# Order of the quantized copies and spacing of the normalized tiles in a layer-norm, attention and ternary FFN kernel

**Profiler page.** How to read it: one execution, slowest core, us unless ns; L and a number is a source line. 1 busy time by engine, 2 the same in 40 slices (tenths; PEclk the granted TensorE clock), 3 DMA queues, 4 the chain that set the end, 5 groups by cost and what they waited for, 6 DMA issues and landing times.

```text
span 2487.1 us, 38200 instructions; the slowest of 8 cores (2474.5 to 2487.1 us)
## 1 busy us (share of the span) xinstructions
PE 2422.4 (97%) x12960; PEld 1196.1 (48%) x12960; DVE 1533.5 (62%) x2697; ACT 1102.5 (44%) x1048; POOL 417.6 (17%) x524
## 2 busy tenths in 40 slices
PE   5987999999999999999999999999999999999999
PEld 3543455555555555555555444444444444444444
DVE  4455266666665666665666565677765577776834
ACT  4654233333333333457777533444543444443400
POOL 0000100000000000000000011454533444540100
PEclk9998999999999999999999999999999999999999
DMA  9745756646565647845654468655459955459999
GB/s 228 202 144 147 187 108 120 126 100 123 111 118 88 127 100 150 196 113 82 126 117 79 81 120 158 127 90 87 85 96 151 152 87 92 85 92 235 230 249 286
DMA packets 264717, 335.50 MB, mean 135 GB/s; under 512 B 162896, under 2 KB 195664, under 8 KB 261328
## 3 DMA queue, kind: packets, MB, share of 16 engines
q0 software_dynamic: 48512, 171.99, 39.3%
q1 hardware_dynamic: 212560, 135.89, 22.6%
q10 hardware_dynamic: 3456, 25.17, 3.0%
HBM read 358.15 MB, written 71.31 MB: 173 GB/s over the span
## 4 chain that ended last, share of the span: by engine, by line
PE 81%; DMA 8%; DVE 5%; issue 3%; ACT 3%; SPq 1%; DVEq 0%; ACTq 0%; POOL 0%; POOLq 0%
PE sc L612 13%; PE pa L464 13%; PE pa L460 10%; PE sc L661 9%; PE pa L612 5%; PE pav L531 4%; PE sc L487 4%; PE pa L661 3%; DMA out<-AR 3%; PE pa L552 3%; PE sc L464 3%; PE pav L612 3%; PE pa L569 3%; PE sc L460 3%; PE pav L494 2%
## 5 line engine op out<-in xcount | busy, mean ns | idle before, releaser
L1214 ACT ACTIVATE AR<-AR 128x2048 f16<-128x2048 bf16 (+1 forms) x200 | 362.9, 1840 | 182.8 <-DMA AR<-wd 155.8
L464 PE MATMUL pa<-AR 128*128 128x512 bf16 x1536 | 356.6, 379 | 0.0
L612 PE MATMUL sc<-AR 128*128 128x512 f16 x1552 | 341.5, 379 | 0.0
L811 DVE CUSTOM_DVE_ANT_0 sc<-sc,MASK 128x1920 f32<-128x1920 f32 x128 | 276.8, 2162 | 72.3 <-PE sc L487 71.6
L1204 ACT COPY AR<-pav 128x1024 bf16<-128x1024 bf16 x95 | 96.2, 1012 | 480.5 <-PE pav L494 480.5
L1195 ACT ACTIVATE AR<-sc,smx 128x2176 bf16<-128x2176 f32 x128 | 266.1, 2079 | 10.3 <-DVE smx L814 6.7
L460 PE MATMUL pa<-AR 128*128 128x512 bf16 x1152 | 268.4, 379 | 0.0
L661 PE MATMUL sc<-AR 128*128 128x512 f16 x1120 | 255.9, 381 | 5.5 <-ACT SIL L1286 4.7
L612 PEld LDWEIGHTS sc<-AR 128*128 128x128 f16 x1552 | 151.8, 98 | 183.2
L464 PEld LDWEIGHTS pa<-AR 128*128 128x128 bf16 x1536 | 142.4, 98 | 150.0
L661 PEld LDWEIGHTS sc<-AR 128*128 128x128 f16 x1120 | 110.0, 98 | 139.6 <-issue 9.1
(11 more groups left out here) (145 smaller groups left out, 3161.1 us busy)
## 6 DMA issues: line engine op xcount, KB each, us to landing
AR<-wg POOLq DMA_DIRECT2D x64, 512.0 KB, 5.3
AR<-wu POOLq DMA_DIRECT2D x64, 512.0 KB, 5.4
AR<-wd POOLq DMA_DIRECT2D x40, 512.0 KB, 8.3
AR<-x_tm ACTq DMA_DIRECT2D x16, 1024.0 KB, 7.2
d_v<-AR SPq DMA_DIRECT2D x24, 512.0 KB, 5.9
d_k<-AR SPq DMA_DIRECT2D x24, 512.0 KB, 6.9
AR<-d_k POOLq DMA_DIRECT2D x16, 768.0 KB, 7.5
AR<-d_v POOLq DMA_DIRECT2D x16, 768.0 KB, 5.4
```

Source lines behind the costliest of these rows:

```text
L464: mm = e.matmul(bank, AR[:, w0:w0 + 128], tokens(0, b if kind == "k" else 4 + b, k), start=(k == 0), stop=(k == DC - 1))
L612: mm = e.matmul(BANK[BANK_OF[use]], f16(w0 + k * 128, 128), a[:, k], start=(k == 0), stop=(k == 7))
L811: chain(e.tensor_tensor_reduce(SC[:, 128:2048], SC[:, 128:2048], MASK[:, 128 * t + 128:128 * t + 2048], -SCALE, 3e38, ALU.add, ALU.min, sm ...
L1214: e.sign(f16(w0, cols), AR[:, w0:w0 + cols]).then_inc(s_sign, 1)
```

**Timings so far.**

| what | value |
|---|---|
| time, three runs | 2492.63, 2496.13, 2660.07 us |
| profiled execution, its time | 2488.62 us |
| profiled execution, its span | 2487.1 us (cores 2474.5 to 2487.1) |
| PE busy over the span | 2422.4 us, 97% |
| DVE, ACT, POOL busy | 62%, 44%, 17% |
| PE busy in 150 to 175 us, granted clock | 22.62 of 25 us, 0.93 |
| PE busy in 225 to 250 us, granted clock | 24.10 of 25 us, 0.93 |

**Reference program.**

```python
def rms_norm(x, eps=1e-8):
    mean = jnp.mean(x, axis=-1, keepdims=True)
    var = jnp.var(x, axis=-1, keepdims=True)
    return (x - mean) / jnp.sqrt(var + eps)

def activation_quant(x):
    s = 127.0 / jnp.max(jnp.abs(x), axis=-1, keepdims=True)
    return jnp.clip(jnp.round(s * x), -128, 127) / s

def ternary_matmul(x, w):
    return jnp.matmul(x, jnp.sign(w).T)

# x: (2, 4096, 2048); 16 heads of 128; window of 2048 keys; FFN width 8192
xn = layernorm(x)
q, k, v = xn @ Wq, xn @ Wk, xn @ Wv            # split in heads
attn = softmax(windowed_causal(q @ k.T) / sqrt(128))
s = (attn @ v) @ Wo
xq = activation_quant(rms_norm(xn))
p = silu(ternary_matmul(xq, W_g)) * ternary_matmul(xq, W_u)
g = silu(ternary_matmul(p, W_d))
out = x + s * g
```

**Modification.** On VectorE, an own tile is rounded ahead of the next tile's scales and of the statistics of the tile after that. On ScalarE, the quantized copy of tile i is made in turn i, not in turn i+1, after the turn's evictions; normalizing tile i+1 follows it, and the load of x for tile i+3 is issued right after the eviction of tile i's transposes. SyncE issues the transposing DMA of tile i in turn i, and the store of tile i-1 ahead of it. Tiles 8 to 15 come every 1.5 units in place of every 2, own tiles at the units of `OWN_AT`, every 2.5 on average (the last at 42, as before). The four loads of the first query weights each wait for a load of x two tiles later.

```diff
--- before.py
+++ after.py
@@ -114,11 +114,16 @@
          ("k", 3): 144, ("q", 3): 168, ("v", 3): 192}
 
 OT0 = 16
+OWN_AT = (25, 28, 30, 33, 35, 38, 40, 42)
 
 
 def tile_at(i):
 
-    return max(0, 2 * i - 4)
+    if i < 8:
+        return max(0, 2 * i - 4)
+    if i < OT0:
+        return 12 + (3 * (i - 8) + 1) // 2
+    return OWN_AT[i - OT0]
 
 
 def evicted_after(i):
@@ -774,12 +779,12 @@
             statistics(1)
             scales(0)
             for i in range(CT):
+                if i >= OT0:
+                    rounding(i)
                 if i + 1 < CT:
                     scales(i + 1)
                 if i + 2 < CT:
                     statistics(i + 2)
-                if i >= OT0:
-                    rounding(i)
 
             def evict(u):
                 b = u // 4
@@ -1152,10 +1157,15 @@
 
                 if i >= 2:
                     evict_xn(i)
+                if OT0 <= i < CT - 3:
+
+                    e.wait_ge(s_xn, i + 1)
+                    e.wait_ge(s_xc, i - OT0 + 1)
+                    load_x(i + 3)
                 if 2 <= i <= 6:
 
                     roots(i + 1)
-                if i + 1 < CT:
+                if i + 1 < CT and i < OT0:
                     normalize(i + 1)
                 if i < 2:
                     evict_xn(i)
@@ -1168,19 +1178,12 @@
                 if i + 1 < OT0:
                     e.wait_ge(s_xn, i + 2)
                     load_x(i + 4)
+                if i >= OT0:
+                    quantized(i)
+                    if i + 1 < CT:
+                        normalize(i + 1)
                 if i == 0 or 6 <= i < CT - 2:
                     roots(i + 2)
-                if i > OT0:
-                    quantized(i - 1)
-                if OT0 <= i < CT - 3:
-
-                    e.wait_ge(s_xn, i + 1)
-                    e.wait_ge(s_xc, i - OT0 + 1)
-                    load_x(i + 3)
-            while u < 48:
-                evict(u)
-                u += 1
-            quantized(CT - 1)
             while u < UNIT0:
                 evict(u)
                 u += 1
@@ -1331,15 +1334,13 @@
             e.dma_start(out=IDN[:], in_=ident_in).then_inc(s_id, 16)
             b = 0
             for i in range(CT):
-                if i >= OT0 + 2:
-                    store_xq(i - 2)
                 while b < UNIT0 // 4 and ORDER0.index(4 * b + 3) < evicted_after(i):
                     spill(b)
                     b += 1
                 if i > OT0:
-                    transpose_xq(i - 1)
-            store_xq(CT - 2)
-            transpose_xq(CT - 1)
+                    store_xq(i - 1)
+                if i >= OT0:
+                    transpose_xq(i)
             store_xq(CT - 1)
 
             e.wait_ge(s_xn, CT)
@@ -1542,7 +1543,7 @@
                             in_=wk[0, :, c * 2048:(c + 1) * 2048]).then_inc(s_wk0[c], 16)
             for c in range(4):
 
-                i = 8 + 2 * c
+                i = 10 + 2 * c
                 e.wait_ge(s_x[i % 3], 16 * (i // 3 + 1))
                 e.dma_start(out=AR[:, WX + c * 2048:WX + (c + 1) * 2048],
                             in_=wq[0, :, c * 2048:(c + 1) * 2048]).then_inc(s_w[WX], 16)
```

**Effect.** The edit hardly moved the run time (-0.36%).

| | before | changed |
|---|---|---|
| median of 19 runs | 2492.63 us | 2483.87 us |
| lowest | 2488.56 us | 2479.65 us |
| ratio, 95% interval | | 0.9964, 0.9953 to 0.9975 |
| profiled execution, time; span | 2488.62; 2487.1 us | 2498.22; 2496.6 us |
| first score matmul (start of attention), 8 cores | 282.0 to 289.1, mean 285.8 us | 272.7 to 283.7, mean 276.7 us |

The account below looks back on a forecast made before the run. TensorE bounds the kernel but starves where x tiles are normalized beside the first projections: 28 us lost before, 12 us of new waits, 16 won. 2496 - 16 = 2480, called 2479 us, 8 in 10 between 2465 and 2492.

Parts of the forecast that it names:

- What bounds the stage: Normalizing beside first projections: a 14.0 us ring per own tile starves TensorE, 17.1 us idle, 4.6 us lowered clock, 175 to 225 us.
- Normalize behind the copy costs TensorE 1.2 us at seven own tiles, 9 us: At own tiles, eviction, copy and normalize take 4.6 us against one 3.4 us unit: new waits of about 9 us.
- Closer tiles 8 to 15 cost 3 us: Tiles 8 to 15, every 1.5 units, ask more of the DMA queues: 3 us put on that.
- The sum, 28 us lost before less 12 us of new waits, 16 won: On TensorE's path: 17.1 + 4.6 + 6.5 = 28 us lost before, 12 us of new waits, 16 us won.
- The strongest way to the other side: Closer tiles 8 to 15 outrun the loads, late normalize waits 4 us a tile at lowered clock: whole gain eaten, 2505 us.

**Why the prediction came out right in direction and half in size.**

The cause of the gain: before, a ring of x load (6.6 us), statistics, root, quantized copy (1.9 us) and subtraction turned once in 14.0 us per own tile for four tiles, and TensorE starved beside it. With the copy in its own turn and the rounding ahead of the next statistics, the load and the statistics left the path, and what was left is a chain of copy, normalize, transposes, one projection unit and its eviction, 9.2 us. The kernel fell from 2492.63 to 2483.87 us (medians of 19 runs), ratio 0.9964, and the start of attention from 285.8 to 276.7 us in the mean of the cores. Why it was not more: the transposing DMA that frees the copy's buffer takes up to 15.35 us when it runs beside a load of x, and on some cores ScalarE waited for it.

VectorE's new order is needed: with the rounding alone put back behind the statistics the ratio to before was 1.0049, and a turn took 13.8 us. ScalarE's new order was not taken out by itself. The new spacing alone kept the ring and gave 1.0004. The new order alone, with the old spacing, gave 1.0026, because there the transposing DMA was slowed on every core; with an ordinary DMA in its place, which leaves the tile untransposed, it gave 0.9930.

- **What bounds the stage** (17.1 us idle and 4.6 us of lowered clock in 175 to 225 us, from the 14.0 us ring): right. On core 3 the idle time there fell to 7.3 us. With the new order, the old spacing and an ordinary DMA in place of the transposing one, idle time and lowered clock between 100 and 250 us fell from 27.0 to 9.8 us in the mean of the cores, so nearly all of this loss hung on the order.
- **Normalize behind the copy costs TensorE 1.2 us at seven own tiles, 9 us:** right in kind and near in size. With new order, old spacing and an ordinary DMA in place of the transposing one, TensorE waited 8.9 us in seven waits, the longest 1.3. The changed kernel had 11.1 us in seven on core 3: six of 1.28 us, and one of 3.5 us that came behind a wait of ScalarE for a spill to land.
- **Closer tiles 8 to 15 cost 3 us:** about right. On core 3 TensorE waited 0.81 us for normalize at three of these tiles, at 91, 104 and 117 us, 2.4 us in all. On other cores the first of these waits took up to 2.7 us. They are waits for the normalized tile; that the DMA queues were to blame, as the prediction has it, was not shown.
- **The sum, 28 us lost before less 12 us of new waits, 16 won:** this step failed, by the size of what stays lost. The 28 us were close (27.0 in the mean of the eight cores), but in place of 12 us the changed kernel still lost 16.6: 14.4 us idle and 2.2 us by a lowered clock, which the sum put at nothing. Attention so began 9.1 us earlier in the mean, and the time fell by 8.8. On core 3, from which the sum was read, it came true (16.3 us earlier), and that is partly luck: on cores 0 and 6, which weren't held up either, attention began only 8.4 and 8.3 us earlier, and on cores 4 and 5 only 4.1 and 2.8 us.
- **The term that the sum lacks:** the chain of store, transposing DMA and copy. On four cores of the profiled execution it held up ScalarE's copy, by 0.7, 0.9, 3.9 and 7.2 us, and on core 5 it raised TensorE's waits in this stage to 17.1 us. The prediction took the copy of 1.92 us as free to start once the eviction was done. In fact it waits until the transposing DMA of the tile before has read the buffer, and that DMA took 4.4 us with nothing beside it but 15.35 us when a 1 MB load of x was issued 0.9 us behind it. Before, with 14.0 us between two copies, there was room for it; at 9.2 to 12.7 us there isn't always. With new order, new spacing and an ordinary DMA attention began 3.0 us earlier than in the changed kernel, so this chain is some 3 us of the missing 7; the rest is the lowered clock, the wait for the spill and the cores that had lost less than core 3 to begin with, and was not taken apart by a run.
- **The strongest way to the other side** (loads outrun, normalize 4 us late a tile, the whole gain eaten, 2505 us): it did not come in the changed kernel, but the whole gain was eaten in a variant, by another road. With the new order and the old spacing the ratio was 1.0026 (0.9998 to 1.0055) and TensorE waited 25.4 us on one core for normalize, behind two slowed transposing DMAs. Replacing the transposing DMA by an ordinary one turned this into 0.9930 and moved the start of attention from 283.7 to 268.8 us.

So what the respacing does here is mainly to shift the loads of x away from the transposing DMAs: from within 1.3 us at two tiles on seven of eight cores to 1.2 us or more at every tile on six of eight. Without that conflict it wins nothing: with ordinary DMAs the new spacing started attention at 273.7 us (mean of cores 0 to 5), the old one at 268.8. That a load issued close by is what slows the transposing DMA rests on the pattern over 421 of them, on the last one of the kernel before, which took 13.4 to 15.5 us behind four weight loads, and on the runs that take the transposing DMA away. No run moved a load alone.

The Trainium skill, DMA: Bandwidth & Descriptors, section Issuing engines are not separate DMA queues, says that DMAs started by ScalarE, SyncE or GpSimd run on the same 16 DMA engines and interleave. By that rule a load issued on ScalarE's queue can slow a transposing DMA of SyncE's, and the trace agrees (4.3 us alone, 9.05 us in the median with a load issued close to it). Sharing alone doesn't seem to account for the longest: 0.5 MB and 1 MB in 15.35 us are about 100 GB/s, while the changed kernel moved 265 GB/s on core 4 between 25 and 50 us. Why it is so slow stays open.

**What to carry to other kernels.**

When a ring of waits is broken, list every chain that had slack in the old turn and give each its length in the new one, the DMAs that free small single buffers first, with their longest and not their median duration. Look at the slowest core and at the spread of the cores: core 3 by itself, on which the conflict didn't occur, would have called this forecast exact. Where two settings are changed together, try each with the suspected conflict taken out; the order alone looked useless until the transposing DMA was replaced by an ordinary one.

**What the runs showed of the hardware.**

- A transposing DMA of 512 KB between two places in SBUF took 4.3 us alone (median of 197) and 7.6 to 16.8 us (median of 40: 9.05) when ScalarE issued a 1 MB load of x between 0.5 us ahead and 1.2 us behind it; with the load 2.8 to 3.6 us behind, the median was 4.4. The eight with the load 0.82 to 0.97 us behind took 11.7 to 16.8 us. An ordinary DMA of the same bytes took 2.9 to 7.5 us in the 13 cases with a load of x as close, and 2.9 us in the median of the other 113 (2 kernels, the longest 4.8).
- Behind four weight loads of 512 KB, issued by GpSimd 0.5 to 2.1 us ahead, the same transposing DMA took 13.4 to 15.5 us on the eight cores of the kernel before, and 13.0 to 17.0 us on those of the kernel with the new spacing alone.
- After its wait of 8.6 us TensorE ran its next eight transposes in 1.01 us, after the usual 1.3 us wait in 0.61. With the long waits gone (25.4 us in all fell to 11.0) the granted clock of 200 to 225 us rose from 0.76 to 1.00 on core 5 (new order, old spacing, transposing against ordinary DMA), so a wait that long costs more than its own length.
- In the profiled execution of the changed kernel TensorE waited 10.8 us in the attention stage of core 4 for the exponentials, and ScalarE 12.8 us for the transposing DMAs of the probabilities. Whether that is the same conflict was not tried.
